# Layer norm in place in a ring of six x buffers, in place of four x buffers and two output buffers

## The chip, the cores and the metric

The kernel runs on one core of a Trainium2 chip. A core has TensorE (PE), VectorE (DVE), ScalarE (ACT), GpSimd (POOL) and SyncE (SP), which run their own instruction streams and meet at semaphores, and 16 DMA engines that all of them share. The metric is the device time of one launch in microseconds, as a median of several runs.

## The reference

`x` has 100000 rows (nodes) of 128 float32, and there are 25000 edges with sorted destinations. Cut to what matters:

```python
h = jnp.maximum(_layernorm(x, axis=-1), 0.0)
# layer 0: edge messages are added into h, then two products with batch norm
messages = h[src] + relu(edge_attr @ We + be)
agg = segment_sum(messages, dst, num_segments=N)
h0 = (1.0 + epsilon) * h + agg
h0 = relu(batchnorm(h0 @ W1 + b1)); h0 = relu(batchnorm(h0 @ W2 + b2))
x = x + h0
# layer 1: layer norm again, a graph convolution over the same edges
h = jnp.maximum(_layernorm(x, axis=-1), 0.0)
x = x + segment_sum(norm[:, None] * h[dst], src, num_segments=N) @ W.T + b
```

The change lies in the first line, the first layer norm.

## The kernel before

The kernel has stages: a set-up block, the LN pass (functions returned by `layer_norm_and_messages`), the scatter of the edge sums with the first product, a second pass, and a third pass with layer 1. Each engine's program runs the stages one after the other without a common barrier; only semaphores order them.

The LN pass has NL = 49 steps. In step k a block of 128 x 16 = 2048 rows of `x` (1 MB; partition p holds 16 consecutive rows, 8 KB) is normalised and written to `table` in HBM, and 512 edges are turned into messages.

- SyncE: `load(k)` (L433) waits until ScalarE has applied half a block k-4 (`n_h`), issues that half of the x load (`load_big`, L285), and the same for the second half; then the transposed edge features (every fourth step) and the key row for an equality compare (every third step), and then `store(k - 4)` (L457), which writes the normalised rows of block k-4 from the output buffer `hb[k % 2]`.
- GpSimd: 49 groups of four indirect gathers of source rows (L473), then the first 8 groups of scatters (L203), each of which first waits for a number of landed blocks (`n_landed`) that holds its destinations.
- VectorE: in iteration k the statistics of block k+2 (L489) and of its edge rows (L492), the small chain that ends with `nm(k+1)` (L520), the messages of group k (L528, L533), and in every third iteration from 10 to 43 an equality compare (L234).
- ScalarE: `apply(k)` (L579): waits for `nm(k)`, then for store(k-2) to have landed (L576, since store(k-2) reads the output buffer that apply(k) writes) and counts it in `n_landed`, then 16 activations that write relu(x * rs + nm) from the x buffer into the output buffer; then the edge features (L593), the square root for block k+2 (L573), and in some steps a copy of sums (L262).
- TensorE: edge features and, with each compare, sums within equal destinations.

There are four x buffers of 8 KB per partition (three in `n_x`, one in the third of the spare part of `big`), and two output buffers `hb` in the first two parts of the same spare. `n_x` is given back after the stage: the scratch of the next stages (`rows_all`, `work`) lies over it. The spare part of `big` is used again only later.

The last block overlaps the one before it, so its store leaves out the first SEEN_BIG = 22 partitions. Behind the LN pass, ScalarE issues two key rows, waits for the last two stores and counts them (L984 to L986); GpSimd waits for all 49 landed blocks before its next scatter.

## Time and profile before

| | us |
|---|---|
| median of 3 runs | 1890.04 (1888.34 to 1892.37) |
| profiled execution | 1891.96 |
| its span | 1890.2 |

| busy over the span | us | share |
|---|---|---|
| PE | 1376.2 | 73% |
| DVE | 1285.3 | 68% |
| ACT | 1182.7 | 63% |
| POOL | 1212.3 | 64% |

Instruction times in the profile are microseconds from the start of the span. Each row of a timeline has the start, the length and the instruction with the line of the kernel; "x16" means that 16 of them were merged, and in brackets stands how long the engine sat idle before it and what released it. "Issue" there means that the profile shows nothing that it waited for. SPq, ACTq are the queues that issue DMAs. DMA share is the mean busy share of the 16 DMA engines. A window of a timeline that was cut in time may show a group with fewer instructions.

### The profile page before, as it was taken

Reading aid. Unit: us, or ns where it says so; the run is one execution under the profiler, and the core shown is the slowest. Engines: PE = TensorE matmul, PEld = TensorE weight load, DVE = VectorE, ACT = ScalarE, POOL = GpSimd, SP = SyncE. Lnnn points to the kernel's source line nnn. Section 1 sums busy time; section 2 is a strip of 40 time slices with the busy share of each in tenths; the row PEclk is TensorE's granted clock in tenths of the full one; section 3 lists DMA queues with packets and bytes.
Section 4 is the critical chain, followed back from the end, with each engine's and each line's share of the span. In section 5 each row is a group of like instructions: output and inputs, shape, how many; then the busy total and the mean of one; then the engine's idle time right before and its main releaser. Section 6 shows DMA issues by size and latency. Waiting matters only on the chain.

```text
span 1890.2 us, 25594 instructions
## 1 busy us (share of the span) xinstructions
PE 1376.2 (73%) x6464; PEld 853.5 (45%) x6464; DVE 1285.3 (68%) x4654; ACT 1182.7 (63%) x2004; POOL 1212.3 (64%) x1003
## 2 busy tenths in 40 slices
PE   2646555526997999999699978777777576777670
PEld 0123323314666755555344444444443376666660
DVE  5899999974667544444577765445555799999970
ACT  3888889895992476777477766555555444444430
POOL 6666775543666766665777710565675478888887
PEclk9996666657998999999899999999999799999995
DMA  6999999983444899999966559999999656556653
GB/s 232 324 322 321 327 326 311 298 236 68 62 62 88 225 334 329 324 337 340 243 199 206 201 193 416 393 405 406 407 404 407 217 91 95 94 88 95 94 67 33
DMA packets 197662, 454.46 MB, mean 240 GB/s; under 512 B 44772, under 2 KB 96104, under 8 KB 191292
## 3 DMA queue, kind: packets, MB, share of 16 engines
q1 hardware_dynamic: 120262, 399.85, 58.3%
q0 software_dynamic: 75264, 52.35, 19.5%
q10 hardware_dynamic: 2016, 0.92, 0.2%
q8 instruction: 43, 0.70, 0.2%
q14 instruction: 77, 0.63, 0.1%
HBM read 285.58 MB, written 167.43 MB: 240 GB/s over the span
## 4 chain that ended last, share of the span: by engine, by line
PE 26%; DMA 22%; DVE 17%; issue 4%; ACT 3%; POOL 3%; SPq 2%; ACTq 0%; DVEq 0%; POOLq 0%
PE psum L1045 8%; DMA work<-y_feature_major 8%; DMA out_dram<-big 8%; DMA rows<-out_dram 5%; PE psum L952 5%; PE psum L254 4%; PE psum L911 4%; PE psum L919 3%; POOL out_dram L1182 3%; DVE m_st L1216 2%; DVE work L1263 2%; DVE rows L1263 2%; DVE work L1212 2%; DVE work L1250 2%; DVE rows L1250 2%
## 5 line engine op out<-in xcount | busy, mean ns | idle before, releaser
L203 POOL DMA_INDIRECT out_dram<-big,places x196 | 314.4, 1604 | 233.9 <-DMA out_dram<-big,places 123.4
L1182 POOL DMA_INDIRECT out_dram<-big,places x196 | 312.0, 1592 | 70.9 <-issue 55.5
L1170 POOL DMA_INDIRECT big<-out_dram,dst_i x196 | 199.0, 1016 | 202.8 <-SPq L1129 103.6
L1359 PE MATMUL psum<-work,w 128*128 128x512 f32 x392 | 204.5, 647 | 89.5 <-ACT work L1303 89.4
L585 ACT ACTIVATE big<-n_x,n_nm,n_rs 128x128 f32<-128x128 f32 x592 | 231.6, 480 | 44.1 <-issue 44.1
L473 POOL DMA_INDIRECT big<-in_x_dram,src_i x196 | 193.1, 985 | 95.3 <-issue 66.4
L685 POOL DMA_INDIRECT norm<-inv_sqrt_degree,src_i x196 | 187.8, 958 | 67.2 <-issue 62.3
L1191 DVE TENSOR_SCALAR work<-work,cols 128x1024 f32<-128x1024 f32 x98 | 75.2, 767 | 182.9 <-ACT work L1311 182.6
L952 PE MATMUL psum<-work,w 128*128 128x512 f32 x392 | 184.4, 593 | 0.2 <-ACT work L997 0.2
L1045 PE MATMUL psum<-work,w 128*128 128x512 f32 x392 | 172.6, 603 | 14.8 <-ACT work L1035 14.8
L1303 ACT ACTIVATE work<-work,bn_t,bn_s 128x1024 f32<-128x1024 f32 x66 | 81.8, 1239 | 150.9 <-DMA work<-y_feature_major 149.8
L643 DVE BATCH_NORM_STATS2 stat<-psum 128x512 f32 (+2 forms) x202 | 127.0, 671 | 52.3 <-PE psum L1045 52.3
L643 DVE BATCH_NORM_STATS2 stat<-work 128x6 f32<-128x512 f32 (+1 forms) x138 | 84.9, 659 | 100.9 <-ACT work L967 100.9
L254 PE MATMUL psum<-big,e_same 128*128 128x128 f32 x360 | 67.7, 374 | 106.3 <-DVE e_same L234 106.3
L1359 PEld LDWEIGHTS psum<-work,w 128*128 128x128 f32 x392 | 70.1, 199 | 155.7 <-issue 90.0
L976 ACT ACTIVATE rows<-big,work 128x512 f16<-128x512 f16 x196 | 121.9, 717 | 20.7 <-DMA out_dram<-big 20.1
L489 DVE BATCH_NORM_STATS2 n_st<-n_x 128x6 f32<-128x128 f32 x592 | 118.9, 277 | 11.2 <-DMA n_x<-in_x_dram 11.0
L1370 PEld LDWEIGHTS psum<-ident,work 128*128 128x128 f32 x784 | 93.1, 147 | 69.1 <-DVE work L1191 38.9
L1045 PEld LDWEIGHTS psum<-work,w 128*128 128x128 f32 x392 | 72.0, 193 | 115.4 <-issue 62.9
L919 PEld LDWEIGHTS psum<-ident,rows 128*128 128x128 f32 x784 | 88.7, 141 | 73.8 <-DMA rows<-out_dram 45.6
L254 PEld LDWEIGHTS psum<-big,e_same 128*128 128x128 f32 x360 | 65.5, 285 | 123.5 <-DVE e_same L234 118.6
L1311 ACT ACTIVATE work<-psum,bn_t,bn_s 128x1024 f32<-128x1024 f32 x98 | 116.6, 1190 | 4.9 <-PE psum L1359 4.7
(173 smaller groups left out, 3049.9 us busy)
## 6 DMA issues: line engine op xcount, KB each, us to landing
work<-y_feature_major SPq DMA_DIRECT2D x132, 512.0 KB, 5.8
rows<-out_dram SPq DMA_DIRECT2D x98, 512.0 KB, 5.9
rows<-in_x_dram SPq DMA_DIRECT2D x98, 512.0 KB, 12.1
out_dram<-big SPq DMA_DIRECT2D x48, 1024.0 KB, 8.5
out_dram<-big SPq DMA_DIRECT2D x73, 528.0 KB, 14.2
n_x<-in_x_dram SPq DMA_DIRECT2D x74, 512.0 KB, 6.0
y_feature_major<-work SPq DMA_DIRECT2D x66, 512.0 KB, 5.0
rows<-in_src_dram SPq DMA_DIRECT2D x48, 384.0 KB, 3.7
```

Source lines behind the costliest of these rows:

```text
L203: pool.indirect_dma_start(out=table[:, :], out_offset=bass.IndirectOffsetOnAxis(ap=dest[:, t:t + 1], axis=0), in_=flat(msgs)[:, t * D:(t + ...
L254: m = nc.tensor.matmul(tot[:, o * D:(o + 1) * D], pairs(same[g % len(same)], j, o, o + 1), flat(msgs)[:, t * D:(t + 1) * D], start=(j == o ...
L473: pool.indirect_dma_start(out=msgs[:, g, j * D:(j + 1) * D], out_offset=None, in_=x[:, :], in_offset=bass.IndirectOffsetOnAxis(ap=src_i[:, ...
L585: a = act.activation(hb[k % 2][:, c, :], xb[u][:, c, :], ACT.Relu, bias=nm[u][:, c:c + 1], scale=rs[u][:, c:c + 1])
L643: m = dve.bn_stats(kept(stat, n), part)
L685: pool.indirect_dma_start(out=flat(norm)[:, t:t + 1], out_offset=None, in_=dis_tab[:, :], in_offset=bass.IndirectOffsetOnAxis(ap=flat(src_ ...
L919: m = nc.tensor.transpose(psum[k % 2][:, c * P:(c + 1) * P], rows[k % B][:, c, :], ident[:, :])
L952: m = nc.tensor.matmul(psum[2 + k % 2][:, h * BANK:(h + 1) * BANK], w1[:, :], feats[k % 2][:, h * BANK:(h + 1) * BANK], start=True, stop=True)
L1045: m = nc.tensor.matmul(psum[u % 3][:, h * BANK:(h + 1) * BANK], w2[:, :], feats[u % 2][:, h * BANK:(h + 1) * BANK], start=True, stop=True)
L1170: pool.indirect_dma_start(out=edge_rows[:, g * J + j, :], out_offset=None, in_=out[:, :], in_offset=bass.IndirectOffsetOnAxis(ap=dst_i[:, ...
L1182: pool.indirect_dma_start(out=out[:, :], out_offset=bass.IndirectOffsetOnAxis(ap=dest[:, n:n + 1], axis=0), in_=edge_rows[:, n, :], in_off ...
L1359: m = nc.tensor.matmul(psum[u % 2][:, h * BANK:(h + 1) * BANK], w2[:, :], feats[u % 2][:, h * BANK:(h + 1) * BANK], start=True, stop=True)
```

## The change

The two output buffers go. There are six x buffers (XR = 6): three in `n_x` and three in the spare part of `big`, so the memory is the same. `apply(k)` writes the normalised rows over the x rows that it reads, `store(k)` stores them from there, and a buffer is loaded again (block k+6) when its store has landed. The buffers are dealt out so that the last three blocks lie in the spare part.

SyncE's step k is now: store(k-4) (which waits for all of apply(k-4)), the wait for store(k-6) to have landed with the count in `n_landed`, both halves of load(k), edge features and key row. ScalarE's apply has no wait for a store any more. At the end of the stage SyncE, VectorE and ScalarE wait for the stores of blocks 43 to 45, which lie in `n_x`, before the next stage writes over it; ScalarE counts blocks 43 to 48 there.

```diff
--- before.py
+++ after.py
@@ -269,13 +269,16 @@
             ones = sb("ones", [1, P], f32, edge_scope)
 
 
-            RN = 4
+            RN, XR = 4, 6
             EARLY_BIG = 2
             wide = CN * D
             assert spare.shape[1] >= 3 * wide + G1 * P + QW // 2 + 1 + NB
+            aside = [spare[:, n * wide:(n + 1) * wide] for n in range(XR // 2)]
+            in_ring = [t[:, :] for t in ring("n_x", XR // 2, [P, wide], f32, edge_scope)]
+            LAST = [(NBIG - XR // 2 + n) % XR for n in range(XR // 2)]
             xb = [t.rearrange("p (c d) -> p c d", c=CN) for t in
-                  [t[:, :] for t in ring("n_x", RN - 1, [P, wide], f32, edge_scope)] + [spare[:, 2 * wide:3 * wide]]]
-            n_xin = [sems(f"n_xin{h}_", RN) for h in range(2)]
+                  [aside[LAST.index(u)] if u in LAST else in_ring.pop() for u in range(XR)]]
+            n_xin = [sems(f"n_xin{h}_", XR) for h in range(2)]
 
             def big_rows(t, k, lo=0):
 
@@ -285,7 +288,7 @@
             def load_big(sp, i, u, h):
 
                 part = slice(h * wide // 2, (h + 1) * wide // 2)
-                sp.dma_start(xb[u].rearrange("p c d -> p (c d)")[:, part], big_rows(x, RN * i + u)[:, part]).then_inc(n_xin[h][u], 16)
+                sp.dma_start(xb[u].rearrange("p c d -> p (c d)")[:, part], big_rows(x, XR * i + u)[:, part]).then_inc(n_xin[h][u], 16)
 
 
             params = sem("params"); indices = sem("indices"); cleared = sem("cleared"); const = sem("const")
@@ -393,13 +396,12 @@
 
             COLS = CN + J
             n_st = sem("n_st"); n_ch = sem("n_ch"); n_ap = sem("n_ap"); n_mn = sem("n_mn"); n_mv = sem("n_mv"); n_sd = sem("n_sd"); n_iv = sem("n_iv")
-            n_rs = sem("n_rs"); n_nm = sem("n_nm"); n_h = sem("n_h"); n_out = sems("n_out", RN); n_landed = sem("n_landed")
+            n_rs = sem("n_rs"); n_nm = sem("n_nm"); n_h = sem("n_h"); n_out = sems("n_out", XR); n_landed = sem("n_landed")
             g_ea = sems("g_ea", 2); g_xs = sems("g_xs", 2); g_h = sem("g_h"); g_msg = sem("g_msg")
             g_ef = sem("g_ef"); g_er = sem("g_er")
             def layer_norm_and_messages(scope):
 
                 EP = 3
-                hb = [spare[:, v * wide:(v + 1) * wide].rearrange("p (c d) -> p c d", c=CN) for v in range(2)]
                 st = ring("n_st_", RN, [P, COLS, 6], f32, scope)
                 means = ring("n_means", RN, [P, COLS], f32, scope); apart = sb("n_apart", [P, COLS], f32, scope)
                 within = sb("n_within", [P, COLS], f32, scope); between = sb("n_between", [P, COLS], f32, scope)
@@ -431,21 +433,22 @@
 
                 def sync_program(sp):
                     def load(k):
-                        u = k % RN
-                        if has_block(k) and k >= EARLY_BIG:
+                        if k >= RN:
+                            store(k - RN)
+                        if k >= XR:
+                            sp.wait_ge(n_out[k % XR], 16 * (k // XR))
+                            sp.sem_inc(n_landed, 1)
+                        if k >= EARLY_BIG:
                             if k == EARLY_BIG:
                                 sp.wait_ge(g_xs[0], 16 * J)
                             for h in range(2):
-                                wait(sp, n_h, 2 * (k - RN) + h + 1)
-                                load_big(sp, k // RN, u, h)
+                                load_big(sp, k // XR, k % XR, h)
                         edge_features(k)
                         g = early_at(k + 2)
                         if g is not None:
                             wait(sp, s_same, G1 * (g - 1))
                             sp.dma_start(keyT_e[g % 2][:, :], dst[G1 * P * g:G1 * P * (g + 1)].rearrange(
                                 "(a e) -> a e", a=1).broadcast_to((P, G1 * P))).then_inc(s_kin[g % 2], 16)
-                        if has_block(k - RN):
-                            store(k - RN)
 
                     def edge_features(g):
                         c = g // CH
@@ -457,13 +460,15 @@
                     def store(k):
                         sp.wait_ge(n_h, 2 * (k + 1))
                         lo = SEEN_BIG if k == NBIG - 1 else 0
-                        sp.dma_start(big_rows(table, k, lo), hb[k % 2][lo:P].rearrange("p c d -> p (c d)")).then_inc(n_out[k % RN], 16)
+                        sp.dma_start(big_rows(table, k, lo), xb[k % XR][lo:P].rearrange("p c d -> p (c d)")).then_inc(n_out[k % XR], 16)
                     for k in range(NL):
                         load(k)
                     for k in range(NL - RN, NBIG):
                         store(k)
                     sp.wait_ge(s_pay, PLACED)
                     sp.wait_ge(g_msg, NL)
+                    for k in range(NBIG - XR, NBIG - XR // 2):
+                        sp.wait_ge(n_out[k % XR], 16 * (k // XR + 1))
 
                 def gpsimd_program(pool):
                     for g in range(NL):
@@ -485,8 +490,8 @@
                         if has_block(k):
                             for c in range(CN):
                                 if c % C == 0:
-                                    dve.wait_ge(n_xin[c // C][u], 16 * (k // RN + 1))
-                                dve.bn_stats(st[u][:, c, :], xb[u][:, c, :]).then_inc(n_st, 1)
+                                    dve.wait_ge(n_xin[c // C][k % XR], 16 * (k // XR + 1))
+                                dve.bn_stats(st[u][:, c, :], xb[k % XR][:, c, :]).then_inc(n_st, 1)
                         dve.wait_ge(g_xs[k % 2], 16 * J * (k // 2 + 1))
                         for j in range(J):
                             dve.bn_stats(st[u][:, CN + j, :], edges_of(k)[:, j, :]).then_inc(n_st, 1)
@@ -572,17 +577,11 @@
                         act.wait_ge(n_mv, k + 1)
                         act.activation(sd[u][:, lo:COLS], var[u][:, lo:COLS], ACT.Sqrt, bias=lneps[:, 0:1], scale=1.0 / D).then_inc(n_sd, 1)
 
-                    def landed(k):
-                        act.wait_ge(n_out[k % RN], 16 * (k // RN + 1))
-                        act.sem_inc(n_landed, 1)
-
                     def apply(k):
                         u = k % RN
                         act.wait_ge(n_nm, k + 1)
-                        if k >= 2:
-                            landed(k - 2)
                         for c in range(CN):
-                            a = act.activation(hb[k % 2][:, c, :], xb[u][:, c, :], ACT.Relu, bias=nm[u][:, c:c + 1],
+                            a = act.activation(xb[k % XR][:, c, :], xb[k % XR][:, c, :], ACT.Relu, bias=nm[u][:, c:c + 1],
                                                scale=rs[u][:, c:c + 1])
                             if c % C == C - 1:
                                 a.then_inc(n_h, 1)
@@ -784,8 +783,8 @@
                     wait(sp, s_same, G1 * (g - 1))
                     sp.dma_start(keyT[g % 2][:, 0:n], dst[G1 * P * g:G1 * P * g + n].rearrange(
                         "(a e) -> a e", a=1).broadcast_to((P, n))).then_inc(s_kin[g % 2], 16)
-                for u in range(RN):
-                    sp.wait_ge(n_out[u], 16 * ((NBIG - u + RN - 1) // RN))
+                for u in range(XR):
+                    sp.wait_ge(n_out[u], 16 * ((NBIG - u + XR - 1) // XR))
                 sp.wait_ge(dis_ready, 16 * HALVES)
                 sp.wait_ge(w_step, 4)
 
@@ -859,6 +858,8 @@
 
                 dve.wait_ge(n_h, 2 * NBIG)
                 dve.wait_ge(s_pay, PLACED)
+                for k in range(NBIG - XR, NBIG - XR // 2):
+                    dve.wait_ge(n_out[k % XR], 16 * (k // XR + 1))
                 dve.tensor_reduce(least, flat(dst_k).rearrange("p (g j) -> p g j", j=G1), mybir.AxisListType.X, ALU.min).then_inc(w_min, 1)
                 for g in range(PLACED, NS):
                     compare(dve, g, same, keyT)
@@ -978,11 +979,14 @@
                 act.wait_ge(g_msg, NL)
                 act.wait_ge(n_h, 2 * NBIG)
                 act.wait_ge(s_pay, PLACED)
+                for k in range(NBIG - XR, NBIG - XR // 2):
+                    act.wait_ge(n_out[k % XR], 16 * (k // XR + 1))
+                    act.sem_inc(n_landed, 1)
                 for g in (PLACED, PLACED + 1):
                     act.dma_start(keyT[g % 2][:, :], dst[G1 * P * g:G1 * P * (g + 1)].rearrange(
                         "(a e) -> a e", a=1).broadcast_to((P, G1 * P))).then_inc(s_kin[g % 2], 16)
-                for k in (NBIG - 2, NBIG - 1):
-                    act.wait_ge(n_out[k % RN], 16 * (k // RN + 1))
+                for k in range(NBIG - XR // 2, NBIG):
+                    act.wait_ge(n_out[k % XR], 16 * (k // XR + 1))
                     act.sem_inc(n_landed, 1)
                 for g in range(PLACED, NS):
                     for n in counted(g):
```

## Rows read from the trace of the kernel before

**Rows 1.** The page's throughput in 40 equal slices of the span.

```profile
GB/s 232 324 322 321 327 326 311 298 236 68 62 62 88 225 334 329 324 337 340 243 199 206 201 193 416 393 405 406 407 404 407 217 91 95 94 88 95 94 67 33
```

**Rows 2.** Busy us by stretch: PE, PEld, DVE, ACT, POOL, then clock, DMA share, GB/s.

```profile
60.00:300.00 240.00, 129.69 (x356) 65.48 (x356) 217.32 (x1060) 205.82 (x532) 164.41 (x167) 0.74 0.93 321
300.00:400.00 100.00, 55.30 (x172) 29.98 (x171) 95.66 (x472) 90.06 (x233) 45.83 (x30) 0.65 0.98 304
400.00:425.30 25.30, 4.08 (x4) 1.00 (x4) 11.74 (x49) 24.27 (x63) 13.73 (x9) 0.50 0.68 192
```

**Rows 3.** ScalarE in order of time: start, length, instruction, idle before.

```profile
48.62 6.26 ACT L585 ACTIVATE big<-n_x,n_nm,n_rs 128x128 f32<-128x128 f32 x16 [1.56 <-issue]
...
55.47 6.25 ACT L585 ACTIVATE big<-big,n_nm,n_rs 128x128 f32<-128x128 f32 x16
...
64.52 6.26 ACT L585 ACTIVATE big<-n_x,n_nm,n_rs 128x128 f32<-128x128 f32 x16 [2.12 <-issue]
```

**Rows 4.** SyncE's DMA issues in order of time, loads and stores.

```profile
36.49 3.40 SPq L288 DMA_DIRECT2D n_x<-in_x_dram  x2
...
40.42 0.43 SPq L460 DMA_DIRECT2D out_dram<-big  x1
...
46.77 0.43 SPq L460 DMA_DIRECT2D out_dram<-big  x1
...
55.28 0.43 SPq L460 DMA_DIRECT2D out_dram<-big  x1
```

**Rows 5.** Landing times, of the x loads (60 to 400 us) and stores.

```profile
n_x<-in_x_dram SPq DMA_DIRECT2D x62, 512.0 KB, 6.0
...
DMA to landing us min/median/max: 4.0/8.5/10.0
```

**Rows 6.** Waits, 60 to 300 us: us in total, times, longest.

```profile
ACT big L585 <- issue: 34.2, 19, 3.8
...
DVE n_st L489 <- DMA n_x<-in_x_dram: 9.9, 10, 2.1
...
DVE n_iv L504 <- ACT n_sd L573: 9.3, 9, 1.6
```

**Rows 7.** VectorE in order of time: statistics L489, messages L533, nm L520.

```profile
46.43 3.17 DVE L489 BATCH_NORM_STATS2 n_st<-n_x 128x6 f32<-128x128 f32 x16
...
106.34 0.86 DVE L489 BATCH_NORM_STATS2 n_st<-n_x 128x6 f32<-128x128 f32 x4
...
266.36 3.19 DVE L489 BATCH_NORM_STATS2 n_st<-big 128x6 f32<-128x128 f32 x16
...
273.01 3.35 DVE L489 BATCH_NORM_STATS2 n_st<-n_x 128x6 f32<-128x128 f32 x16
...
288.57 0.69 DVE L533 SCALAR_TENSOR_TENSOR big<-g_hs,g_ef 128x512 f32<-128x512 f32 x1
...
292.40 3.19 DVE L489 BATCH_NORM_STATS2 n_st<-n_x 128x6 f32<-128x128 f32 x16
...
387.75 3.19 DVE L489 BATCH_NORM_STATS2 n_st<-n_x 128x6 f32<-128x128 f32 x16
...
392.45 0.17 DVE L520 SCALAR_TENSOR_TENSOR n_nm<-n_means,n_rs 128x20 f32<-128x20 f32 x1
```

**Rows 8.** ScalarE at the end of the LN pass, in order of time.

```profile
396.94 6.25 ACT L585 ACTIVATE big<-n_x,n_nm,n_rs 128x128 f32<-128x128 f32 x16
...
403.77 0.78 ACT L262 ACTIVATE big<-psum,sign 128x640 f32<-128x640 f32 x1
...
405.52 6.26 ACT L585 ACTIVATE big<-n_x,n_nm,n_rs 128x128 f32<-128x128 f32 x16 [0.97 <-issue]
```

**Rows 9.** The hand-over: a piece of the chain, then GpSimd's timeline.

```profile
425.26 19.99 DMA out_dram<-big
...
417.99 1.57 POOL L203 DMA_INDIRECT out_dram<-big,places  x1 [0.30 <-issue]
...
446.19 1.55 POOL L203 DMA_INDIRECT out_dram<-big,places  x1 [26.63 <-ACTq L986]
```

## The prediction

> **What bounds the kernel now.** I read four kinds of view, in this order: the page's slices, the busy time by stretch, the instructions of ScalarE and of SyncE's queue in order of time, and the waits. The profiled execution took 1891.96 us, its span is 1890.2 us, and the median of three runs is 1890.04 us; they stand within 0.1% of each other, so I make the sum in microseconds of the profiled execution and take it off the median.
>
> The diff touches one stage, the LN pass, which runs from the start to 425.3 us, and the hand-over behind it. In that stage three resources are nearly full at once [rows 1, 2]: from 60 to 300 us the DMA engines are busy for 0.93 of the time, VectorE for 217.3 of 240 us and ScalarE for 205.8. None is at its own limit, so something passes the idle time around.
>
> That something shows in two lists side by side. ScalarE's apply of block 2 starts at 48.62 us, of block 3 at 55.47, of block 4 at 64.52 [rows 3]. SyncE issues the stores of blocks 0, 1 and 2 at 40.42, 46.77 and 55.28 us [rows 4]. The differences are 8.2, 8.7 and 9.2 us, and a store lands 8.5 us (median, at most 10.0) after its issue [rows 5]. So apply(k) starts when store(k-2) has landed: the two output buffers make a ring of two. The profile books this wait as "issue", 34.2 us in 19 instances in these 240 us [rows 6], because nothing else releases ScalarE there. One turn of the ring is an apply of 6.26 us, then store issue some 0.8 us later, then 8.5 us of landing: 15.6 us for two blocks, 7.8 us each, and measured are 15.9 us from block 2 to block 4 [rows 3]. VectorE's own waits follow from it: 9.3 us on ScalarE's square root (L504), which stands behind the late apply, and 9.9 us on x (L489), since a load waits for the apply four blocks back [rows 6].
>
> **The change part by part.**
>
> *Output buffers gone, apply in place.* The 784 activations stay 784, each with the same shape; reading from and writing to either home costs the same, 6.26 us for 16 from n_x and 6.25 us from the spare part of big [rows 3]. I cost this at nothing on ScalarE. The wait for store(k-2) goes.
>
> What is next late there? ScalarE alone can do a block in 6.85 us (48.62 to 55.47) [rows 3]. VectorE alone does an iteration in 6.65 us (266.36 to 273.01), and one with an equality compare in 3.2 us more: from L533 at 288.57 to the next statistics at 292.40 are 3.8 us, of which L533 itself (0.69 us, its end overlapped) is 0.6 [rows 7]. So VectorE becomes the pace of the 34 iterations 10 to 43 that hold the 12 compares: 34 x 6.7 + 12 x 3.2 = 266.2 us, where the trace has 106.34 to 387.75 us, 281.4 us [rows 7]. The DMA engines need about as much: share 0.93 up to 300 us and 0.98 after it [rows 2] is 0.93 x 193.7 + 0.98 x 87.8 = 266.2 us at a share of 1.00. Two resources with one floor don't both run without gaps; I take a share of 0.98, 271.5 us, a gain of **10 us**. The floor, 15 us, is one bound; the other is 2 us, if the share can't rise above the 0.98 that shows when scatters run beside and less can be saved before them than I think.
>
> A page bears on the second resource. In the LN pass 321 GB/s move at a share of 0.93, and the slices from the 25th to the 31st of this trace carry 393 to 416 GB/s [rows 1, 2]. The Trainium skill ("DMA: Bandwidth & Descriptors", section "Where 436 GB/s comes from") puts the limit between HBM and SBUF at about 358 GB/s for each core; the slices above it disagree. By 358 GB/s the LN pass would have 10% of room rather than 7%, and the DMA floor would be some 258 us instead of 266; VectorE's floor would then stand alone.
>
> *Before iteration 10.* From 46.43 us (statistics of block 4, iteration 2) to 106.34 us are 8 iterations in 59.9 us [rows 7]. At ScalarE's 6.85 us they take 54.8 us. Here one thing comes on top: load(4) now goes out behind store(0), both after the whole apply(0), instead of ahead of it with its first half issued in mid-apply at 36.49 us [rows 4]. Issued at about 40.9 us and landing 6.0 to 8.5 us later [rows 5], it is there at 47 to 49.5 us, for statistics that began at 46.43: up to 2 us lost once. The gain of this part is **3 us**, bounds 1 and 5.
>
> *The tail.* Statistics of block 46 start at 387.75 us and nm(45) is written at 392.45 [rows 7], but apply(45) starts at 396.94, 4.5 us late, and apply(46) waits another 0.97 us [rows 8]; all four last applies end at 425.3 [rows 9]. Without the held start: 392.6 us, three blocks at 6.85 us, the copy L262 of 0.78 us [rows 8] and 6.26 us, which ends at 420.2: **5 us**. The DMA share there is 0.68 [rows 2], so nothing else comes in its place. Bounds 4 and 6.
>
> *SyncE's order.* In each of its steps now stand: the wait for apply(k-4), store(k-4), the wait for store(k-6) to land, two load halves, then the transposed edge features and the key row as before. Queued behind the new wait are load(k), edge features and keys, and on them wait VectorE and TensorE. Store(k-6) was issued two blocks earlier, some 15.5 us, and the longest landing is 10.0 us [rows 5]; so the wait costs nothing while 5 us of cover remain. It also bumps the count of landed blocks one to two blocks later than ScalarE did; its readers are the early scatters on GpSimd, which come after all 49 groups of gathers in its program and need only the first few blocks (the smallest destinations). Nothing again.
>
> Load(k) itself goes out about 3.5 us later for its first half, behind 1 MB of store. Its cover: nm(k-4) is written in VectorE's iteration k-5, the statistics of k are taken in iteration k-2. Between lie the rest of an iteration (6.7 less the 4.7 us to nm), two iterations and one compare, 2.0 + 13.4 + 3.2 = 18.6 us; apply, and issue with its start, take 6.26 + 1.0 = 7.3 us; 11.3 us are left for a landing that took 6.0 us (loads, median) to 10.0 us (stores, which are last in the group today) [rows 5]. Nothing, with 1 us to spare at the worst.
>
> *The hand-over.* The last store is unchanged and takes 20.0 us from 425.26 us [rows 9]; all engines then wait for it as before. The new waits for blocks 43 to 45 on SyncE, VectorE and ScalarE are for stores issued three applies (over 20 us) before the end: nothing. GpSimd's last early scatter issues at 417.99 us and its next one waits until 446.19 [rows 9]; with 1.6 us of issue and a landing of 4.0 to 8.5 us, as of the other stores [rows 5], it is ready at 424 to 428, so on its path 17 to 21 us come through and no more; the other engines hang on the last store alone. What comes after 445 us is unchanged and moves as a whole.
>
> Sum: 3 + 10 + 5 = **18 us**; bounds 7 and 26 us, cut to 21 to 24 by the scatters. 1890.0 - 18 = **1872.0 us**.
>
> **The rivals.**
>
> *A, forecast:* the ring of two was the pace, the gain is 18 us: 1872 us, its own range 1866 to 1879.
>
> *B, the DMA engines take over.* Share 0.98 to 1.00 with scatters beside, at only 304 GB/s [rows 2], speaks for it: if those 304 GB/s and the 321 before are nearly all that this mix of packets gets, the middle gains 2 us instead of 10, start and tail 5 to 8. Gain 8 us: 1882 us. Against it: single stretches between have room (0.93).
>
> *C, it doesn't do what it says:* the wait for a landed store only moves from ScalarE to SyncE, now for k-6, and its loads come so late that VectorE waits for x in place of ScalarE for stores. Gain 0 to 2 us: 1889 us. For it: VectorE waits for x 10 times already [rows 6]. Against: the 15.5 us between issue and wait.
>
> *D, slower: loads behind stores.* The four-block chain is apply(k), store and load issue, landing L, statistics, nm(k+4): 7.3 + L + 12.5 us (an iteration of 6.7, then 4.7 us to nm, and a third of a compare) = 19.8 + L. VectorE's pace, 7.8 x 4 = 31.3 us, covers L up to 11.5 us; today's mean of 281.4 / 34 = 8.28 us a block, 33.1 us, is lost above L = 13.3 us. With bursts of store and load together L might be 14.5 us, each block 0.3 us over today, 49 blocks 15 us: 1905 us. Against: no landing in the trace is over 10.0 us, and the stores, last of such a group, take 8.5 [rows 5]. The Trainium skill ("DMA: Bandwidth & Descriptors", section "Queues, rings and completion order") says that each DMA engine consumes a queue's descriptors in ring order. That is the mechanism of D: the load can't overtake the store put ahead of it. The 6.0 us of loads (first in a group) against 8.5 us of stores agree with it, and by it loads would take some 8.5 us, below the 11.5 us.
>
> **How the numbers follow.** A 0.58, B 0.22, C 0.12, D 0.08. A difference of 0.2% (3.8 us) is about what a measurement of this kernel can tell from none, so the bound is 1886.3 us. A and B lie below it; of C and B's edge I count 0.12 as the same: faster 0.80, same 0.12, slower 0.08. The range holds A and B: from 1866 us, where the floors allow 24 us, to 1885 us, B with a gain of 5 us. Outside are C, D and little else.
>
> **What the changed profile would show.** Right: ScalarE's wait booked as "issue" before L585 falls from 34.2 us to a few, and what is left follows VectorE's nm; L504's wait for the square root nearly goes; the last apply ends near 407 us; DMA share in 60 to 300 us is 0.96 or more; the last store still takes 20 us. B: share near 1.00, landings over 10 us, VectorE's waits for x grown. C: the end of the pass stays at 425 us with x waits of 30 us. D: landings of loads above 13 us. I would be wrong too if the scatters on GpSimd ran longer beside a fuller DMA and became the last to finish before the hand-over.

## The result

| | before | changed |
|---|---|---|
| median, us | 1889.74 (8 runs, 1885.35 to 1899.28) | 1878.85 (8 runs, 1871.68 to 1881.69) |
| profiled execution, us | 1891.96 | 1873.25 |
| its span, us | 1890.2 | 1871.4 |
| end of the last apply, us | 425.3 | 398.5 |
| first product of the first pass, us | 641.2 | 615.4 |
| start of the last scatter group, us | 886.9 | 874.4 |

The ratio is 0.9919, with a 95% interval of 0.9897 to 0.9941: some 15 us faster (11 to 20); the medians in the table are 10.9 us apart. A second series of the same kernel, five runs beside other runs of before, gave 1875.55 us and 0.9896 (0.9870 to 0.9923). The two profiled executions are 18.7 us apart.

So the time is about what was forecast. But two things hide in it: the LN pass became 26.7 us shorter, not 18, and a third of that is gone by the end of the first pass. Both are readings of two single executions. The profiled one of the changed kernel is 5.6 us below its median; that of the second series, which lies at its median, shows nearly the same times (398.0, 614.7 and 872.2 us for the last three rows of the table).

**The LN pass.** Busy time of the changed kernel in the two stretches of [rows 2], columns as there:

```profile
60.00:300.00 240.00, 138.41 (x377) 70.89 (x377) 234.98 (x1157) 226.05 (x587) 159.23 (x163) 0.74 0.98 349
300.00:400.00 100.00, 49.92 (x158) 27.62 (x157) 89.85 (x434) 91.95 (x238) 55.38 (x37) 0.65 0.94 284
```

VectorE is now busy for 235.0 of 240 us, and the DMA share is 0.98 at 349 GB/s. SyncE issues the store ahead of its two load halves, in order of time (as [rows 4]):

```profile
40.58 0.34 SPq L463 DMA_DIRECT2D out_dram<-big  x1
40.96 1.42 SPq L291 DMA_DIRECT2D big<-in_x_dram  x2
...
47.41 0.34 SPq L463 DMA_DIRECT2D out_dram<-n_x  x1
47.80 2.12 SPq L291 DMA_DIRECT2D big<-in_x_dram  x2
```

The landing times of all stores and of the x loads into `n_x` from 60 to 300 us (as [rows 5]) have changed places, from 8.5 and 6.0 us to 5.7 and 8.0. The load stands behind the store now:

```profile
DMA to landing us min/median/max: 4.1/5.7/8.7
...
n_x<-in_x_dram SPq DMA_DIRECT2D x34, 512.0 KB, 8.0
```

The waits of ScalarE and VectorE from 60 to 300 us (as [rows 6]; us in total, times, longest). The 34.2 us of "issue" before the applies are gone, and so is the wait for the square root; ScalarE now waits for VectorE's variance:

```profile
ACT n_sd L578 <- DVE n_var L521: 13.8, 8, 2.1
...
DVE n_st L494 <- DMA n_x<-in_x_dram: 1.2, 2, 1.0
DVE n_st L494 <- DMA big<-in_x_dram: 0.7, 1, 0.7
```

The points at which the terms of the sum can be read, on VectorE and on ScalarE: statistics of block 4, of block 12 (iteration 10), of block 46 (iteration 44), nm(45), and the applies of blocks 45 and 48 (as [rows 7, 8]):

```profile
47.74 3.19 DVE L494 BATCH_NORM_STATS2 n_st<-big 128x6 f32<-128x128 f32 x16 [0.24 <-DMA big<-in_x_dram]
...
103.90 3.18 DVE L494 BATCH_NORM_STATS2 n_st<-big 128x6 f32<-128x128 f32 x16
...
366.23 3.19 DVE L494 BATCH_NORM_STATS2 n_st<-big 128x6 f32<-128x128 f32 x16
...
370.94 0.17 DVE L525 SCALAR_TENSOR_TENSOR n_nm<-n_means,n_rs 128x20 f32<-128x20 f32 x1
...
371.27 6.25 ACT L584 ACTIVATE n_x<-n_x,n_nm,n_rs 128x128 f32<-128x128 f32 x16
...
392.28 6.25 ACT L584 ACTIVATE big<-big,n_nm,n_rs 128x128 f32<-128x128 f32 x16
```

Apply(45) starts 0.3 us after nm(45) was written at 370.94 us, where it was 4.5 us late before.

**The hand-over.** A piece of the chain, then GpSimd's scatters in order of time (as [rows 9]). The last store takes about as long as before (21.4 us, 20.0 before). The last scatter of one early group is issued at 400.70 us, and the first of the next has to wait 12.0 us; the first group after the early ones starts at 425.89 us, 20.3 us earlier than before:

```profile
398.56 21.39 DMA out_dram<-big
...
400.70 1.55 POOL L203 DMA_INDIRECT out_dram<-big,places  x1 [0.30 <-issue]
414.24 1.56 POOL L203 DMA_INDIRECT out_dram<-big,places  x1 [11.98 <-DMA out_dram<-big,places]
...
425.89 1.60 POOL L203 DMA_INDIRECT out_dram<-big,places  x1 [2.63 <-DMA out_dram<-big,places]
```

**The first pass.** The weight loads of its products, first and last start, in the kernel before:

```profile
L952 PEld LDWEIGHTS psum<-work,w x392: 186/190/192, 641.2 to 911.9; 128*128 128x128 f32 x196
```

with the shares of its chain of work between 560 and 930 us:

```profile
by line: DMA rows<-out_dram 27.1%; PE psum L952 24.8%; PE psum L919 13.3%; PE psum L254 12.8%; ACT work L967 4.5%; SPq L1020 3.8%; PE psum L911 3.3%; SPq L802 2.0%; DVE work L856 1.8%; issue 1.5%; DMA rows<-in_dst_dram 1.5%; SPq L797 1.4%; 
```

and both in the changed kernel:

```profile
L953 PEld LDWEIGHTS psum<-work,w x392: 186/190/337, 615.4 to 895.1; 128*128 128x128 f32 x196
...
by line: DMA out_dram<-big,places 35.3%; POOL out_dram L203 31.1%; issue 11.1%; SPq L1024 3.5%; DVE work L234 3.3%; PE psum L953 2.8%; DMA rows<-in_dst_dram 2.3%; PE psum L1049 2.0%; DVE work L855 1.8%; DMA rows<-out_dram 1.7%; PE psum L920
```

The pass starts 25.8 us earlier and ends 16.8 us earlier. The chain before runs over the row loads and TensorE. In the changed kernel it runs over GpSimd's scatters and their landings (66% together).

### The profile page after: what moved, and what is told of

Read it like the earlier page. It is cut to its first block, busy times and chain, and to the rows that moved or that the text cites. A ratio compares the mean times of both kernels' runs of the same rounds, so it can differ in the third digit from the quotient of the medians.

```text
span 1871.4 us, 25598 instructions
## 1 busy us (share of the span) xinstructions
PE 1370.5 (73%) x6464; PEld 852.9 (46%) x6464; DVE 1283.0 (69%) x4654; ACT 1181.1 (63%) x2004; POOL 1215.5 (65%) x1003
## 4 chain that ended last, share of the span: by engine, by line
DMA 24%; PE 18%; DVE 18%; POOL 8%; issue 6%; ACT 2%; SPq 1%; POOLq 0%; ACTq 0%; DVEq 0%
PE psum L1049 8%; DMA work<-y_feature_major 8%; DMA out_dram<-big 7%; DMA out_dram<-big,places 7%; POOL out_dram L203 6%; PE psum L912 4%; PE psum L254 3%; DVE m_st L1220 2%; DVE work L1267 2%; DVE rows L1267 2%; DVE work L1216 2%; DVE work L1254 2%; POOL out_dram L1186 2%; DVE rows L1254 2%; PE psum L1363 1%
## 5 line engine op out<-in xcount | busy, mean ns | idle before, releaser
L203 POOL DMA_INDIRECT out_dram<-big,places x196 | 315.3, 1609 | 213.4 <-DMA out_dram<-big,places 133.9
L584 ACT ACTIVATE big<-big,n_nm,n_rs 128x128 f32<-128x128 f32 x400 | 156.3, 484 | 0.0
L584 ACT ACTIVATE n_x<-n_x,n_nm,n_rs 128x128 f32<-128x128 f32 x384 | 150.1, 483 | 0.0
```

What stands on the lines that cost most here:

```text
L203: pool.indirect_dma_start(out=table[:, :], out_offset=bass.IndirectOffsetOnAxis(ap=dest[:, t:t + 1], axis=0), in_=flat(msgs)[:, t * D:(t + ...
L584: a = act.activation(xb[k % XR][:, c, :], xb[k % XR][:, c, :], ACT.Relu, bias=nm[u][:, c:c + 1], scale=rs[u][:, c:c + 1])
```

## The experiments

All profiled executions beside each other, in us from the start of the span. "Last group" is the start of the last scatter group. Each row shows one execution, while the ratio comes from all of them. The profiled execution of b_store_first (1885.4 us, median 1875.8) is one of the two longest of nine, and that of b_split_tail (1881.7, median 1877.9) is its slowest.

| kernel | last apply ends | first pass | last group | span | ratio to before (95%) |
|---|---|---|---|---|---|
| before | 425.3 | 641.2 to 912 | 886.9 | 1890.2 | |
| changed | 398.5 | 615.4 to 895 | 874.4 | 1871.4 | 0.9919 (0.9897 to 0.9941) |
| changed, second series | 398.0 | 614.7 to 894 | 872.2 | 1873.7 | 0.9896 (0.9870 to 0.9923) |
| b_store_first | 397.3 | 614.4 to 906 | 885.5 | 1883.7 | 0.9922 (0.9903 to 0.9941) |
| a_load_first | 394.8 | 612.3 to 905 | 883.5 | 1884.0 | 0.9952 (0.9930 to 0.9973) |
| a_wait_back | 397.5 | 614.3 to 896 | 873.1 | 1875.3 | 0.9908 (0.9880 to 0.9935) |
| a_ring4 | 513.1 | 727.6 to 1000 | 979.3 | 1981.2 | 1.0506 (1.0464 to 1.0549) |
| a_no_degrees | 397.5 | 614.4 to 898 | 875.3 | 1876.6 | 0.9935 (0.9902 to 0.9968) |
| b_no_degrees | 422.6 | 637.9 to 909 | 888.3 | 1890.1 | 0.9992 (0.9971 to 1.0014) |
| a_split_tail | 397.0 | 604.4 to 884 | 862.7 | 1863.7 | 0.9874 (0.9834 to 0.9914) |
| a_both | 397.9 | 603.5 to 883 | 859.9 | 1862.0 | 0.9888 (0.9847 to 0.9929) |
| b_split_tail | 419.7 | 624.2 to 899 | 869.9 | 1880.0 | 0.9906 (0.9881 to 0.9932) |
| b_order_split | 399.1 | 604.2 to 888 | 867.5 | 1867.4 | 0.9857 (0.9830 to 0.9883) |
| a_thin_spill | 396.2 | 612.2 to 866 | 846.0 | | |

### Which part of the change opens the LN pass: order or buffers?

The diff does two things at once. It takes away what ScalarE waits for, and it moves the store ahead of the load. The prediction gave everything to the first and nothing to the second. Three kernels fill in the table of the two.

**b_store_first**: the kernel before, the order alone.

```diff
                     def load(k):
                         u = k % RN
+                        if has_block(k - RN):
+                            store(k - RN)
                         if has_block(k) and k >= EARLY_BIG:
...
-                        if has_block(k - RN):
-                            store(k - RN)
```

> The kernel before with one thing changed: SyncE issues store(k-4) ahead of load(k) instead of behind it; four x buffers, two output buffers and ScalarE's wait for store(k-2) stay. Theory 'buffers' (the one of the prediction): the two output buffers are the pace, the order costs or gives nothing; the LN pass ends at 420 us or later, the time is 1886 to 1891 us, ScalarE's wait booked as issue stays above 30 us from 60 to 300 us. Rival 'order': the stores of the changed kernel land in 5.5 us (median of its six-buffer stores from the big tile) instead of 8.5 us because no load stands in front of them; then apply, store issue and landing take 6.26 + 0.4 + 5.5 = 12.2 us for two blocks, under VectorE's 15.7 us, so the wait is there but never last: the pass ends near 400 us, the time is 1876 to 1882 us, the wait on ScalarE is under 10 us.

Measured: 1875.78 us, ratio 0.9922 (0.9903 to 0.9941). Landing of its stores, ScalarE's wait from 60 to 300 us, and the applies' first and last start:

```profile
DMA to landing us min/median/max: 4.2/5.7/8.9
...
ACT big L585 <- issue: 0.9, 2, 0.7
...
L585 ACT ACTIVATE big<-n_x,n_nm,n_rs x592: 477/484/495, 32.9 to 396.8; 128x128 f32<-128x128 f32 x198
```

With two output buffers and the wait still in the code, the wait falls from 34.2 us to 0.9 and the pass ends at 397.3 us. The stores land in 5.7 us, not 8.5. The order alone gives as much as the whole change (0.9922 and 0.9919), so the rival "order" holds and "buffers", as the prediction had it, falls.

**a_load_first**: the changed kernel, the buffers alone.

```diff
                     def load(k):
-                        if k >= RN:
-                            store(k - RN)
                         if k >= XR:
                             sp.wait_ge(n_out[k % XR], 16 * (k // XR))
...
+                        if k >= RN:
+                            store(k - RN)
```

> The changed kernel with SyncE's old order: load(k) first (it waits for store(k-6) alone), store(k-4) at the end of the step. So the buffers' part alone. Theory 'buffers': as good as the changed kernel, 1875 to 1882 us, pass ends at 396 to 402 us, stores land late (8 us) and nobody cares. Rival 'order is needed even with six buffers' (a store behind its load delays the reload of its buffer): pass ends after 410 us, 1885 us or more.

Measured: 1882.83 us, ratio 0.9952 (0.9930 to 0.9973). Landing of its stores and the applies:

```profile
DMA to landing us min/median/max: 4.0/6.9/11.3
...
L584 ACT ACTIVATE big<-big,n_nm,n_rs x400: 477/485/530, 33.7 to 394.3; 128x128 f32<-128x128 f32 x134
```

The pass ends at 394.8 us, the earliest of all, with the old order: the buffers alone also open it. The store lands in 6.9 us and up to 11.3, and nothing suffers. The end of the pass is as the theory "buffers" wanted (even 1.2 us before its 396 to 402), but the time is just above the 1875 to 1882 us it gave: in its profiled execution the first pass takes 292 us, against 280 in the changed kernel (below).

**a_wait_back**: the changed kernel with the wait put back.

```diff
                         act.wait_ge(n_nm, k + 1)
+                        if k >= 2:
+                            act.wait_ge(n_out[(k - 2) % XR], 16 * ((k - 2) // XR + 1))
                         for c in range(CN):
```

> The changed kernel with ScalarE's wait put back: apply(k) waits until store(k-2) has landed, though nothing needs it; order and six buffers stay. Theory 'buffers': this wait is what the gain came from, so the pass ends at 420 us or later and the time is 1886 to 1891 us. Rival 'order': with the store ahead of the load it lands in some 5.5 us, the wait is over before nm(k) is there, the pass ends at 398 to 402 us and the time stays at 1875 to 1882 us.

Measured: 1875.71 us, ratio 0.9908 (0.9880 to 0.9935). ScalarE's wait for stores from 60 to 300 us, and the applies:

```profile
ACT n_x L586 <- DMA out_dram<-big: 0.8, 1, 0.8
...
L586 ACT ACTIVATE big<-big,n_nm,n_rs x400: 477/483/508, 32.8 to 397.0; 128x128 f32<-128x128 f32 x134
```

The wait costs 0.8 us when the store goes first. So the pass ends at 425 us with load first and wait, and between 394 and 399 us with each of the three other combinations. The hold was the product of two things, a store that lands in 8.5 us and an engine that waits for it two blocks on; removing either removes it, and removing both, as the change does, gives no more than one. One rival is left for the buffers' part: the six-buffer ring also lets a load go out earlier, since it no longer waits for the apply four blocks back. a_load_first has both at once, and no run had six buffers, the load first and the wait, so how much of its gain is the wait and how much the earlier load stays open.

**a_ring4**: a ring of four in place.

```diff
-            RN, XR = 4, 6
+            RN, XR = 4, 4
...
-            in_ring = [t[:, :] for t in ring("n_x", XR // 2, [P, wide], f32, edge_scope)]
+            in_ring = [t[:, :] for t in ring("n_x", 3, [P, wide], f32, edge_scope)[:XR // 2]]
```

The second pair of lines keeps the memory of `n_x` as large as with six buffers.

> The changed kernel with a ring of four x buffers instead of six (still in place): load(k) waits for store(k-4), issued just before it on the same queue. By the four-block chain of the prediction: apply 6.3, store issue 0.4, landing 5.5, load issue 0.8, load landing about 6, then 12.5 us to nm(k+4) are 31.5 us, against VectorE's 31.3: the pass ends within 5 us of the changed kernel's 398.6 us, 1877 to 1884 us. Rival: landings under this load are nearer to 8 us each, the chain is 36 us, 9.0 us a block, and the pass ends at 440 us or later, 1910 us and more.

Measured: 1986.3 us, ratio 1.0506 (1.0464 to 1.0549), the pass ends at 513.1 us. SyncE's issues in order of time, and its stores' landing:

```profile
222.47 0.80 SPq L291 DMA_DIRECT2D n_x<-in_x_dram  x2
223.32 0.43 SPq L463 DMA_DIRECT2D out_dram<-n_x  x1
232.54 0.80 SPq L291 DMA_DIRECT2D n_x<-in_x_dram  x2
233.38 0.43 SPq L463 DMA_DIRECT2D out_dram<-big  x1
242.73 1.57 SPq L291 DMA_DIRECT2D big<-in_x_dram  x2
...
DMA to landing us min/median/max: 3.9/8.5/9.7
```

The change does have a price, and six buffers keep it hidden. With four, load(k) waits for the store issued in its own step. From store 223.32 to load 232.54 are 9.2 us, and the next store can only follow that load: 10.1 us a block, on SyncE alone. My chain of one block counted the landing once in four blocks; SyncE's program counts it once in every block, since it does nothing else while it waits. And the store landed in 8.5 us again, as it does with the load first: the load of the step before is issued 0.8 us ahead of it. The rival had the landings right (near 8 us each), but its 9.0 us a block and 440 us for the end of the pass were still too low.

### Where a third of the gain goes

**a_no_degrees** and **b_no_degrees**: no degree gathers between the scatter groups, on the changed kernel and on the one before.

```diff
-    EACH = 2
+    EACH = 0
```

> The changed kernel, where GpSimd does no degree gathers between its scatter groups (EACH = 0): all 196 come after the last scatter, before anyone needs them. Question: of the 27 us that the LN pass is shorter, only some 11 to 15 arrive at the end; where do the rest go? Theory 'scatters': GpSimd's chain of scatter groups (7.8 us of issue, 2.5 us for two degree gathers, 4 to 6 us of landing, 15.9 us a group from the 23rd on) is now the last thing in the first pass, which ends 17 to 18 us after the last group; without the gathers a group takes some 13.4 us, the last group starts 30 us or more before 874 us, and the first pass ends at 880 to 885 us instead of 892: 1867 to 1873 us. Rival 'DMA': the first pass is bound by the DMA engines (share 1.00 to 1.05), GpSimd only waits beside it: time stays at 1875 to 1882 us.

> The same edit on the kernel before (EACH = 0, nothing else). Theory 'scatters': there the scatter chain was not last (its chain of work runs over TensorE and the loads of the first pass, and the first pass ends 22 us after the last group), so the edit gives less than in the changed kernel: 0 to 4 us, 1886 to 1890 us. If it gives the same 8 to 10 us as in the changed kernel, the scatters bound both and the loss of the gain needs another cause.

Measured: 1878.64 us, ratio 0.9935 (0.9902 to 0.9968), no gain over the changed kernel; and 1890.07 us, 0.9992 (0.9971 to 1.0014). GpSimd in order of time, one group's end and the next one's start, first the changed kernel:

```profile
687.86 1.55 POOL L203 DMA_INDIRECT out_dram<-big,places  x1 [0.30 <-issue]
689.72 1.02 POOL L684 DMA_INDIRECT norm<-inv_sqrt_degree,src_i  x1 [0.30 <-issue]
691.04 0.98 POOL L684 DMA_INDIRECT norm<-inv_sqrt_degree,src_i  x1 [0.30 <-issue]
696.05 1.61 POOL L203 DMA_INDIRECT out_dram<-big,places  x1 [4.03 <-DMA out_dram<-big,places]
```

then without the degree gathers:

```profile
678.76 1.55 POOL L203 DMA_INDIRECT out_dram<-big,places  x1 [5.71 <-DMA out_dram<-big,places]
...
686.23 1.55 POOL L203 DMA_INDIRECT out_dram<-big,places  x1 [0.30 <-issue]
695.80 1.55 POOL L203 DMA_INDIRECT out_dram<-big,places  x1 [8.03 <-DMA out_dram<-big,places]
```

The 2.6 us of gathers are gone, and the wait for the landing is 8.0 us instead of 4.0. Over the last 16 groups a group takes 16.1 us with the gathers and 16.0 us without. The gathers were covered by the landings, and GpSimd's time for them is not what limits the scatters. The rival "DMA" of the expectation had the time right; what in the landings takes the time is the next question.

**a_thin_spill**: is it the traffic beside them? The changed kernel stores and loads again only 64 of the 512 KB of each block that the first pass spills, so it leaves out most of this data; it ran once.

```diff
-            sp.dma_start(ys[SPILT.index(u)][:, :], spilled(y1_s, B * i + u)).then_inc(sem[u], 16)
+            sp.dma_start(ys[SPILT.index(u)][:, 0:P], spilled(y1_s, B * i + u)[:, 0:P]).then_inc(sem[u], 16)
...
-                    sp.dma_start(spilled(y1_s, k), ys[SPILT.index(u)][:, :]).then_inc(p1_out[u], 16)
+                    sp.dma_start(spilled(y1_s, k)[:, 0:P], ys[SPILT.index(u)][:, 0:P]).then_inc(p1_out[u], 16)
```

> The changed kernel, where the first pass stores only 64 of 512 KB of each spilt y block and the later passes load only that part, so its later times and its output don't count; only the stretch of the first pass is read. Theory 'DMA': in the first pass of the changed kernel (280 us, DMA share 1.00 to 1.05) the landing of the scatters, and with it the 15.9 us of a group, is set by the traffic beside them; with a third of the bytes gone a group takes under 14 us, the last one starts 25 us or more before 874 us and the first pass takes under 258 us. Rival 'scatter latency': the read-modify-write of a group takes its time whatever runs beside it; groups stay above 15.2 us and the pass above 268 us.

Measured, in the first pass alone. Busy time from 700 to 800 us of the changed kernel (columns as in [rows 2]):

```profile
700.00:800.00 100.00, 93.18 (x419) 54.91 (x417) 44.13 (x69) 68.39 (x70) 62.25 (x44) 0.98 1.03 322
```

and of this one, with the first and last start of its scatters:

```profile
700.00:800.00 100.00, 99.55 (x459) 59.95 (x458) 48.88 (x76) 74.32 (x77) 69.66 (x50) 1.00 0.93 241
...
L203 POOL DMA_INDIRECT out_dram<-big,places x196: 1552/1566/4202, 298.7 to 846.0; - x196
```

The DMA share falls from 1.03 to 0.93 and the throughput from 322 to 241 GB/s, the last group starts at 846.0 us instead of 874.4, and the pass takes 254 us instead of 280. The last 16 groups take 14.4 us each instead of 16.1 (615.1 to 846.0 us, against 617.5 to 874.4). That lies between the two theories, which wanted under 14 and above 15.2. So the traffic beside them is a part of a group's time, and how the rest divides into the scatter's own work and the traffic that is left stays open. In all kernels but two the pass ends 20 to 23 us after the last group started: there the scatters end last. The two are the one before, 25.5, and b_split_tail, 29.5, where the scatters had room.

This tells where the gain went. The first pass moved up by 25 to 29 us in the kernels with a short LN pass and the last store in one piece, but the scatters moved up by less: group 8 started at 446.2 us before, and at 425.9 in the changed kernel, about 434.7 in b_store_first and 432.1 in a_load_first. More groups then start within the first pass, 16 before, 17 in the changed kernel and 18 in b_store_first and a_load_first, at about 16 us each instead of 12 (the groups from 425.9 to 562.5 us of the changed kernel took 12.4 us each). The passes of these kernels take 271, 280, 292 and 292 us. (a_ring4 also has 17 and takes 273 us, at 15.7 us a group.) That the size of the loss is this overlap is argued from the timelines; no run changed the overlap alone, and b_store_first's median says that most of its executions lose less than the profiled one.

### The hand-over

**a_split_tail**, **b_split_tail**, **b_order_split**: the last store in two, of 10 and 96 partitions, on the changed kernel, on the one before, and on b_store_first.

```diff
+                        if lo:
+                            cut = P - 96
+                            base = N - P * CN
+                            few = table[bass.ds(base + lo * CN, (cut - lo) * CN), :].rearrange("(p c) d -> p (c d)", c=CN)
+                            sp.dma_start(few, xb[k % XR][lo:cut].rearrange("p c d -> p (c d)")).then_inc(n_few, 16)
+                            lo = cut
                         sp.dma_start(big_rows(table, k, lo), xb[k % XR][lo:P].rearrange("p c d -> p (c d)")).then_inc(n_out[k % XR], 16)
```

This is the edit of a_split_tail. Each of the three also declares `n_few` and waits for it wherever the last store is waited for, and the other two have `hb[k % 2]` for `xb[k % XR]`.

> The changed kernel with its last store (106 partitions, 20 us to land at a DMA share of 0.15 to 0.3) cut into one of 10 and one of 96 partitions. The Trainium skill ('DMA: Bandwidth & Descriptors', section 'Why a DMA increments its semaphore by 16 and not by 1') says a DMA is spread over the largest number of engines up to 16 that divides its outer size: 2 for 106, 16 for 96, 10 for 10. Theory: the store lands in 4 to 6 us, ScalarE's first L977-like activation starts when VectorE's keys are there, at 412 us instead of 420, and GpSimd's eighth early scatter group is no longer held from 402 to 414 us; 8 us are gained at the hand-over and arrive, since both chains move: 1868 to 1873 us. Rival: the key rows' landing (8 us) is what all wait for, or the scatters eat it: 1876 to 1881 us.

> The kernel before with its last store in two parts (10 and 96 partitions), nothing else. The hand-over edit alone. On the changed kernel it gave 13 us. If the last store is a bound of its own, independent of the LN pass, it gives 8 to 13 us here too: 1877 to 1883 us. If it paid only because the changed kernel runs its eighth early scatter group into the last store (held 12 us), it gives 8 us at most, since here that group is issued before that store: 1882 to 1888 us.

> The kernel before with SyncE's store ahead of its load and the last store in two parts; four x buffers, two output buffers and ScalarE's wait stay. If the six-buffer ring adds nothing to the order, this is as fast as the changed kernel with the last store in two parts (1865 us): 1862 to 1869 us. If the ring adds something, it is slower than 1870 us.

Measured: 1865.47 us, ratio 0.9874 (0.9834 to 0.9914); 1877.89 us, 0.9906 (0.9881 to 0.9932); 1868.07 us, 0.9857 (0.9830 to 0.9883). ScalarE at the hand-over of a_split_tail:

```profile
397.20 0.82 ACTq L993 DMA_DIRECT2D rows<-in_dst_dram  x2
408.93 3.17 ACT L984 ACTIVATE rows<-big,work 128x512 f16<-128x512 f16 x5 [11.99 <-DVE work L840]
```

ScalarE starts at 408.93 us instead of 420.06 and waits for VectorE, no longer for a store; the wait of the held scatter group falls from 12.0 to 6.4 us, and the part of 96 partitions (768 KB) lands in 6.9 us. So the 21 us of the last store were a bound of their own, and it was this store that held the group for about half of its wait. In its profiled execution the first pass starts 11 us and ends 12 us earlier than in the changed kernel's. By the ratios the edit gives 4 to 9 us there (0.9874 against 0.9896 and 0.9919), which is within the intervals. On the kernel before the same edit is clear of them and gives 18 us by the ratio, more than the 8 to 13 I gave it: group 8 there started at 427.8 us instead of 446.2, since GpSimd too had waited for this store. (Its LN pass happened to end at 419.7 us; three profiled executions with the old order and the old wait ended it at 419.7, 422.6 and 425.3 us.)

b_order_split and a_split_tail are the same within their intervals. Two small edits to the kernel before, with no new ring, give 1.4% where the change alone gives 0.8 to 1.0%.

**a_both**: the last store in two and no degree gathers.

> The changed kernel with both edits (no degree gathers between scatter groups, last store in two parts). If each removes a bound of its own, the gains add: 1858 to 1866 us. If the scatters are the only bound behind the LN pass, the cut store adds nothing to the first edit: 1867 to 1873 us.

Measured: 1866.88 us, 0.9888 (0.9847 to 0.9929), as a_split_tail. The degree gathers give nothing here either.

**after_again**: the changed kernel once more, beside b_split_tail and b_order_split.

> The changed kernel itself, on the same chip and beside the same runs of the kernel before as the three others of this group, so that they can be set against it: 1874 to 1881 us.

Measured: 1875.55 us.

## Why the prediction was right, and where it was not

- **The pace of the LN pass before** (the ring of two output buffers, 7.8 us a block): right. Every kernel in which the store goes first or the wait is gone, and whose ring has its full length, ends the pass at 395 to 399 us, earlier than the 407 us of the prediction.
- **"The wait for store(k-2) goes"** as the cause, and **SyncE's order at nothing**: wrong in the step that prices the order. I read that a store lands in 8.5 us and took it for a property of the store. It was its place: behind two load halves. By my own cycle, 6.26 + 0.4 + 5.7 us of landing make 12.4 us for two blocks, 6.2 us each, and the wait is out of the way. [Rows 4, 5] held this: loads, first in the group, 6.0 us; stores, last in it, 8.5 us. I used that difference for rival D alone, the harm to the loads, and not for the good of the stores.
- **Before iteration 10**, 3 us: measured 2.4 (106.34 to 103.90 us). The late load(4) cost under 1 us, of up to 2: the statistics of block 4 start 1.3 us later than before, but the first apply too starts 1.0 us later (34.3 against 33.3 us), and VectorE waited 0.24 us for this load and 0.7 us for the next.
- **The middle**, 10 us: measured 19.1, outside its bounds of 2 and 15. This is the term that was mis-sized. From 103.90 to 366.23 us are 262.3 us, where I took 271.5 for a DMA share of 0.98. The share is 0.98 up to 300 us, but at it 349 GB/s move, 356 for a whole share, where before 321 / 0.93 were 345. Behind 300 us it is 0.94: the scatters start at much the same time as before (303 and 296 us), so the shorter stretch holds five starts of scatter groups and not six. The sum for the shorter stretch is 0.98 x 196.1 + 0.94 x 66.2 = 254 us of full engines, not 266. I had treated the share as an amount of work that stays the same. VectorE's floor was also 4 us too high: its iterations run in 6.6 us, and in 9.75 us with a compare (statistics at 241.56 and 251.31 us), and 22 x 6.6 + 12 x 9.75 = 262.2 us is what it took. (Against the other profiled executions with the old pass, the gain of the pass is 21 to 24 us instead of 26.7.)
- **The tail**, 5 us: measured 5.2 (from 387.75 to 425.26 us before, 366.23 to 398.54 now).
- **The new wait on SyncE**, nothing: right for six buffers. With four the kernel is 96 us slower than before and some 110 us slower than the changed one, so the zero stands on the two blocks of cover that I named.
- **GpSimd's limit at the hand-over**, 17 to 21 us: measured 20.3, though by another way: its eighth early group ran beside the last store and waited 12.0 us.
- **"What comes after 445 us moves as a whole"**: wrong. This is the step that made the sum look right: 26.7 us came, and 9.0 were lost within the first pass (25.8 us at its start, 16.8 at its end). I had read the chain of the kernel before, which passes over TensorE and the row loads there, and not how near the scatters ran beside it: the pass ended 25.5 us after the last group started, against 21 where they bind, so they had some 4 us of slack. It may be less: in b_no_degrees, with the old LN pass, it ends 21 us after. The prediction looked for the scatters to become the last only before the hand-over; there the store is still last in the changed kernel (it lands at 419.95 us), and they become the last in the pass behind it.
- **Rivals.** B, the DMA engines as the next bound, is half true: they didn't stop the LN pass, where VectorE is busy for 235.0 of 240 us, but the scatters take a part of the gain back in the first pass, and the traffic beside them is a part of their time (a_thin_spill). By the median alone 1878.9 us lies between A (1872) and B (1882), so the time doesn't tell them apart; the end of the LN pass does. C and D didn't come: loads landed in 8.0 us at the median (8.4 into the spare part), below the 11.5 us from which they would have cost. The Trainium skill ("DMA: Bandwidth & Descriptors", section "Queues, rings and completion order") has descriptors of one queue consumed in ring order; loads and stores that trade places trade their landing times here, 6.0 and 8.5 us for 8.0 and 5.7, which agrees. By it I should have expected both halves of the trade. The other use of a page, a DMA floor of some 258 us by 358 GB/s, has a slip: the bytes of these two stretches, 321 GB/s for 193.7 us and 304 for 87.8, are 248 us at that rate. Nothing in the sum used it.

So 1872.0 us lay within 0.4% of 1878.9 us, but with one term too small by 9 us and one loss of about the same size left out. The mechanism in the LN pass was right; that the number came so near is in part luck.

## What to carry to other kernels

When an engine waits for a transfer, look first at what stands ahead of that transfer in its queue. Issuing the one that someone waits for before the one with slack can do what extra buffers do, for two moved lines. And before a gain is carried past a hand-over, ask of every chain there, not only of the one that ended last, how much slack it has; a chain that doesn't move up with the rest takes the difference.

## What I had not expected of the hardware

- A store of 106 partitions (848 KB) takes 20.0 and 21.4 us to land, at a DMA share of 0.26 (425.3 to 445 us before), while 1 MB from 128 partitions takes 5.7 us at the median in the changed kernel, whose share is 0.98 up to 300 us. Cut into 10 and 96 partitions, it no longer shows up as a wait, and the 96 land in 6.9 us. The Trainium skill ("DMA: Bandwidth & Descriptors", section "Why a DMA increments its semaphore by 16 and not by 1") has a DMA run on the largest number of engines up to 16 that divides its outer sizes, which makes two for 106 and 16 for 96. The times agree with that; which engines were used no view here shows.
- The waits for the landing of GpSimd's scatters took up what was taken from the instructions beside them: without the gathers they grew from 133.9 us in all to 183.3, and a group stayed at 16 us. With 241 GB/s beside them in place of 322 a group took 14.4 us.
- The busy share of the DMA engines is not a fixed amount of work for the same bytes. From 60 to 300 us, GB/s divided by the share is 345 before, 356 in the changed kernel, 355 in b_store_first and 366 in a_load_first, so the order of store and load alone does not set it. What does is open.
